# Spreading a Toeplitz build over the steps, dropping the setup barrier, moving a residual convolution, and decoding from another engine's normalisation

## The diff under test

Four things change. (1) The setup block with its barrier is gone: its loads, constants and weights stand in the first half's block, with semaphore waits at the first use, VectorE's share of the weights behind step -3. (2) The sync engine's Toeplitz transfers are issued a few in each step, behind that step's own; the second half's weights are loaded in step 14. (3) The residual convolution and the scale stand at the head of the second half's block, on other PSUM banks; `toep` therefore stays allocated. (4) `xd` is gone: decoding and mask read Pool's `xn`, which for the last group is made for each unit as soon as its variance is known.

```diff
-        with nc.Block() as block:                     # setup: loads, constants, weights
-            @block.sync
-            ...
-                eng.wait_ge(s_w, 16 * len(loads))
             @block.sync
             def _(eng):
+                load_x(eng, 0)
+                for dst, src in loads:
+                    eng.dma_start(dst, src, allow_slow_non_contiguous=True).then_inc(s_w, 16)
+                for u in range(1, XB):
+                    load_x(eng, u)
...
-                def toeplitz():
-                    for h in range(HEADS):
-                        eng.dma_start(band[h]..., toep[:, 0:2, :, :]...).then_inc(s_band, 16)
-                    eng.wait_ge(s_band, 16 * HEADS)
-                    for h in range(HEADS):
-                        eng.dma_start(diagonal, res_k[h].partition_broadcast(TOK)).then_inc(s_band, 16)
-                    eng.wait_ge(s_band, 32 * HEADS)
-                    for h in range(HEADS):
-                        eng.dma_start(toep[:, h, :, :], band[h]...).then_inc(s_toep, 16)
+                def toeplitz(u):
+                    if 0 <= u < HEADS // 2:
+                        for h in range(2 * u, 2 * u + 2):
+                            eng.dma_start(band[h]..., toep[:, 0:2, :, :]...).then_inc(s_band, 16)
+                    elif HEADS // 2 <= u < HEADS // 2 + HEADS:
+                        h = u - HEADS // 2
+                        eng.wait_ge(s_band, 16 * HEADS)
+                        eng.dma_start(diagonal, res_k[h].partition_broadcast(TOK)).then_inc(s_band, 16)
+                    elif NU - 4 <= u < NU - 1:
+                        eng.wait_ge(s_band, 32 * HEADS)
+                        for h in range(HEADS)[3 * (u - NU + 4):3 * (u - NU + 4) + 3]:
+                            eng.dma_start(toep[:, h, :, :], band[h]...).then_inc(s_toep, 16)
...
-                toeplitz()
-                n_late = late_loads()
-                steps(eng, run)
+                def run_and_load(u, *rest):
+                    run(u, *rest)
+                    toeplitz(u)
+                    return late_loads() if u == NU - 2 else 0
+                n_late = steps(eng, run_and_load)
...
                 def conv(u, par, tap):                # TensorE, first half
                     if tap == 0:
                         since(eng, s_pad, u)
+                        if u == 0:
+                            eng.wait_ge(s_scaled, 1)
...
+                def run_and_scale(u, *rest):          # VectorE, first half
+                    run(u, *rest)
+                    if u == -FRONT:
+                        weights()                     # what the setup block did, behind s_w
...
-                for h in range(HEADS):                # TensorE, end of the first half
-                    residual(h)
-                    if h == 5:
-                        scale()
...
+                for h in range(HEADS):                # TensorE, head of the second half
+                    residual(h)
+                    if h == 1:
+                        scale_by_row()
+                    if h == 4:
+                        scale_spread()
+                eng.wait_ge(s_gx, 5)
                 begin(0, range(4))
+                for a in range(2):
+                    eng.wait_ge(s_resd[a], HEADS)
...
-        at_end = Plan(..., norm (10, 13), whole (12, 12), ...)
+        at_end = Plan(..., whole (9, 12), ...)
...
-                def norm_t2(g, un):                   # VectorE, second half
-                    nth(eng, s_br, g, 2, un)
-                    for t in range(UT):
-                        ins = eng.tensor_scalar(xd[:, un, t, :], t2[:, un, t, 0:44], bmv[:, un, t, 0:1],
-                                                brs[:, un, t:t + 1], ALU.subtract, ALU.mult)
-                    ins.then_inc(s_xd, 1)
...
                 def decode(g):
-                    nth(eng, s_xd, g, 2, 1)
-                    ... both(xd[:, :, :, 16:44]) ...
+                    nth(eng, s_xn, g, 2, 1)
+                    ... both(xn[:, :, :, 16:44]) ...
...
                 def norm_whole(g, un):                # Pool, second half
                     nth(eng, s_br, g, 2, un)
+                    if g > 0:
+                        eng.wait_ge(s_mk, 2 * g)
```

More of the change, by code:

```diff
@@ L122, in build @@
         ones = sb("ones", [P, P])
+        toep = sb("toep", [P, HEADS, 2, TOK])
         mhalf = sb("mhalf", [P, 8])
@@ L208, in load_x @@
             eng.dma_start(xs[:, u % XB, :, :], x_v[u]).then_inc(s_x[u % XB], 16)
-        with nc.Block() as block:
-            @block.sync
[L212 to L217, removed]
-                eng.wait_ge(s_w, 16 * len(loads))
[L220 to L297, removed]
@@ L367, in res_bank @@
         def res_bank(h, a):
-            return (ps_x, ps_c[0], ps_t, ps_q)[2 * (h % 2) + a]
+            return bank[4 + 2 * (h % 2) + a]
         def stored(eng, pair_sem, u, par, back=0):
@@ L381, in at @@
             def at(s):
-                run(s, s % 2, *(0 <= s + ahead < NU for ahead in (FRONT, 2, 1, 0, -1)))
-            for s in range(-FRONT, NU):
-                at(s)
+                return run(s, s % 2, *(0 <= s + ahead < NU for ahead in (FRONT, 2, 1, 0, -1)))
+            return sum(at(s) or 0 for s in range(-FRONT, NU))
         with nc.Block() as block:
@@ L452, in group_mean @@
                     since(eng, s_mv, u)
+                    if u == 0:
+                        eng.wait_ge(s_made, 11)
                     since(eng, s_wd, u, FRONT + 1)
@@ L501, in project_q @@
                     since(eng, s_nts, u)
+                    if u == 0:
+                        eng.wait_ge(s_scaled, 2)
                     since(eng, s_l2, u, 1)
@@ L616, in run @@
                         attn3_by_token(u, 1)
-                def residual(h):
-                    for a in range(2):
-                        if h >= 2:
-                            eng.wait_ge(s_resd[a], h - 1)
-                        eng.matmul(res_bank(h, a)[:, :], toep[:, h, a, a * P:(a + 1) * P],
-                                   v_of_head(h, a), start=True, stop=False,
-                                   skip_group_check=True)
-                    low, high = slice(0, CT), slice(P - CT, P)
-                    for a, rows, cols in ((0, low, high), (1, high, low)):
-                        ins = eng.matmul(res_bank(h, a)[cols, :],
-                                         toep[rows, h, 1 - a, a * P + cols.start:a * P + cols.stop],
-                                         v_of_head(h, 1 - a, rows), start=False, stop=True,
-                                         skip_group_check=True)
-                        ins.then_inc(s_res, 1)
@@ L635, in scale, with biases @@
-                def scale():
-                    eng.wait_ge(s_gx, 1)
-                    eng.transpose(ps_w[0:1, 0:P], gmx[:, 0:1], ident[:, :])
-                    eng.transpose(ps_w[0:1, P:2 * P], gmx[:, 1:2], ident[:, :]).then_inc(s_gp, 1)
-                    eng.wait_ge(s_gx, 4)
-                    eng.matmul(ps_w[:, 2 * P:2 * P + 1], ones[0:1, :], gmx[0:1, 5:6], start=True, stop=True).then_inc(s_gp, 1)
-                steps(eng, run)
-                eng.wait_ge(s_toep, 16 * HEADS)
+                def biases():
+                    eng.wait_ge(s_w, 16 * len(loads))
+                    eng.wait_ge(s_zero, 2)
+                    for i in range(2):
+                        eng.matmul(ps_q[:, i:i + 1], wqkv[:, i * C:(i + 1) * C], bcol[:, 0:1], start=(i == 0), stop=True,
+                                   skip_group_check=True)
+                    eng.matmul(ps_t[:, 0:C], bcols[:, :], wqkv[:, 2 * C:3 * C], start=True, stop=True).then_inc(s_bias, 1)
@@ L645, in _, with run_and_bias @@
+                def run_and_bias(u, *rest):
+                    run(u, *rest)
+                    if u == -FRONT:
+                        biases()
+                eng.wait_ge(s_made, 8)
+                steps(eng, run_and_bias)
                 column_sums(NU - 1, (NU - 1) % 2)
                 attn3_v(NU - 1, (NU - 1) % 2)
-                for h in range(HEADS):
-                    residual(h)
-                    if h == 5:
-                        scale()
             @block.vector
@@ L804, in run @@
                         add_t(u + 2, par)
-                def copy_residual(h):
-                    eng.wait_ge(s_res, 2 * h + 2)
-                    eng.tensor_copy(v_of_head(h, 1),
-                                    res_bank(h, 1)[:, :].rearrange("p (i d) -> p i d", d=D)).then_inc(s_resd[1], 1)
-                def scale():
-                    eng.wait_ge(s_csd, NU)
-                    eng.tensor_reduce(gmx[:, 0:1], rs_all[:, :, :], AX.XY, ALU.max)
-                    eng.tensor_reduce(gmx[:, 1:2], cs_all[:, :, :], AX.XY, ALU.max).then_inc(s_gx, 1)
-                    eng.wait_ge(s_gp, 1)
-                    eng.tensor_reduce(gmx[0:1, 2:3], ps_w[0:1, 0:P], AX.X, ALU.max)
```

(165 more changed lines are left out.)

15 lines of the change are left out of this document (6 added, 9 removed).

## What the kernel has to compute

```python
x = x + conv3x3_in_8_groups(group_norm(x, 32 groups))        # NHWC, SAME
t = tokens(x)
a = layer_norm(t)                       # and again inside, with gain and shift
q, k, v = heads(a_normed @ w_qkv)       # q scaled by 16 ** -0.5
q_l, k_l = means of q and k over 4 neighbouring tokens
attn1, attn2, attn3 = softmax(q k_l), softmax(q_l k_l), softmax(q_l k)
z = attn2.T / (max row sum * max column sum)                 # over everything
for _ in range(6):
    az = attn2 @ z
    z = 0.25 * z @ (13 I - az @ (15 I - az @ (7 I - az)))
out = attn1 @ z @ (attn3 @ v) + conv_along_tokens(v, res_k)  # 33 taps, by head
t = t + a * omega + out @ w_out + b_out
b = layer_norm(t)
# a 7-layer net of width 40 on nibbles decoded from columns 16:44 of b
t = t + b + 2 * one_hot(net results) * mask(b[0], b[1])      # columns 32:52
```

## Where the time went without the edit

| what | value |
|---|---|
| time, median of 3 runs | 858.26 us (857.17 to 858.72) |
| the profiled execution: time, and its span | 859.86 us, 858.1 us |
| busy: PE, DVE, ACT, POOL | 772.4, 611.7, 423.6, 292.2 us |
| mean granted TensorE clock | 0.965 of full speed |
| PE busy in 0 to 10, 10 to 20 us | 0.08, 4.42 us |
| PE busy in 40 to 50 us | 4.70 us |
| PE busy in 340 to 360 us | 13.54 us |
| PE and DVE busy in 420 to 835 us | 398.85 and 318.37 us |
| PE busy in 835 to 858 us | 12.36 us |

### Profiler output for the unedited kernel

One profiled execution on the slowest core, in us unless ns is written; L12 is line 12 of the kernel. 1 busy time (PEld: TensorE's weight loads), 2 busy tenths in 40 slices (PEclk: granted clock), 3 DMA queues, 4 the chain that ended last, 5 costly groups with the idle time before them and its releaser, 6 DMA issues.

```text
span 858.1 us, 35481 instructions
## 1 busy us (share of the span) xinstructions
PE 772.4 (90%) x15290; PEld 572.1 (67%) x15290; DVE 611.7 (71%) x2222; ACT 423.6 (49%) x937; POOL 292.2 (34%) x489
## 2 busy tenths in 40 slices
PE   2769989898999969699999999999999999999785
PEld 1436656566666643498887787877877877877652
DVE  4358877787788761478887696796786876876852
ACT  1135544555455542164546636556455456456353
POOL 2345665456655640100321322122132122212223
PEclk9879999999999989899999999999999999999788
DMA  5321211112111100201010020110110100000001
GB/s 162 73 73 54 62 39 39 39 52 63 40 39 51 40 25 15 67 12 40 16 28 15 15 65 3 40 41 3 43 37 15 48 20 15 28 15 16 26 2 50
DMA packets 50759, 32.67 MB, mean 38 GB/s; under 512 B 23468, under 2 KB 44460, under 8 KB 50604
## 3 DMA queue, kind: packets, MB, share of 16 engines
q1 hardware_dynamic: 50604, 30.41, 12.2%
HBM read 15.46 MB, written 15.21 MB: 36 GB/s over the span
## 4 chain that ended last, share of the span: by engine, by line
PE 40%; DVE 14%; issue 2%; ACT 1%; SPq 0%; DMA 0%; DVEq 0%; POOL 0%
PE psum L1172 19%; PE psum L1293 8%; PE psum L1216 3%; PE psum L1225 3%; DVE dt L1448 2%; PE psum L1237 2%; DVE mx L1476 2%; DVE wblk L1460 1%; PE psum L1253 1%; DVE st L1437 1%; PE psum L1289 1%; PE psum L1272 1%; DVE e L1480 1%; DVE xd L1524 1%; DVE dt L1449 1%
## 5 line engine op out<-in xcount | busy, mean ns | idle before, releaser
L1172 PE MATMUL psum<-st 64*64 64x80 f32 x3072 | 123.4, 231 | 2.7 <-DVE st L1440 2.6
L1172 PE MATMUL psum<-dt,s2c 64*64 64x80 f32 x3072 | 124.2, 232 | 0.0
L1172 PEld LDWEIGHTS psum<-st 64*64 64x64 f32 x3072 | 111.3, 133 | 15.1 <-issue 8.9
L1172 PEld LDWEIGHTS psum<-dt,s2c 64*64 64x64 f32 x3072 | 111.3, 133 | 10.7 <-issue 4.8
L1359 ACT ACTIVATE s2c<-psum 128x256 f32<-128x256 f32 x192 | 71.5, 384 | 80.2 <-PE psum L1172 79.3
L1448 DVE SCALAR_TENSOR_TENSOR dt<-st,psum 128x256 f32<-128x256 f32 x192 | 79.0, 411 | 17.7 <-ACT s2c L1359 17.7
L478 PE MATMUL psum<-pad,wconv 64*64 64x256 f32 x1152 | 78.4, 410 | 2.0 <-issue 1.9
L1366 ACT ACTIVATE st<-psum 128x256 f32<-128x256 f32 x160 | 60.1, 385 | 32.3 <-PE psum L1172 29.9
L1657 POOL TENSOR_TENSOR brs<-bve,mhalf 128x4 f32<-128x4 f32 x16 | 16.5, 1029 | 160.8 <-DVE bve L1515 160.8
L1466 DVE TENSOR_TENSOR st<-psum,et 128x64 f32<-128x64 f32 x160 | 34.4, 222 | 49.4 <-ACT st L1366 44.1
L1373 ACT ACTIVATE e<-e 128x512 f32<-128x512 f32 x64 | 40.0, 626 | 54.4 <-DVE e L1480 54.4
(11 more groups left out here) (198 smaller groups left out, 1599.1 us busy)
## 6 DMA issues: line engine op xcount, KB each, us to landing
xs<-in_x SPq DMA_DIRECT2D x16, 256.0 KB, 3.0
q_dram<-qsb SPq DMA_DIRECT2D x16, 256.0 KB, 2.0
a_dram<-a_st SPq DMA_DIRECT2D x16, 256.0 KB, 2.2
aw<-a_dram SPq DMA_DIRECT2D x64, 64.0 KB, 2.4
b_q<-q_dram SPq DMA_DIRECT2D x16, 256.0 KB, 2.7
out<-fin SPq DMA_DIRECT2D x8, 512.0 KB, 3.2
band<-toep SPq DMA_DIRECT2D x8, 288.0 KB, 3.3
toep<-band SPq DMA_DIRECT2D x8, 256.0 KB, 3.9
```

What stands on the lines that cost most here:

```text
L1172: ins = eng.matmul(ps_p[q][r, i * SG:(i + 1) * SG], lhs[r, un, pr.start + i, 0:LM], rhs[r, un, pr.start + i, :], start=True, stop=True, sk ...
```

## Measured

New time over old: 1.0197, so slower.

The changed kernel takes 878.5 us (median of 4 runs, 874.6 to 881.23) against 858.49: a ratio of 1.0197 (95% interval 1.0162 to 1.0232), slower by 2%. The forecast was 837 us.

What follows compares the result with a forecast made beforehand. The change was to act where TensorE stands still and, in the second half, on VectorE in the chain at each turn's start: 7 + 6.5 + 5 + 5 - 2 = 21.5 us off 858.3, so 837 us, 829 to 846.

Steps and rivals of the forecast that it cites:

- way to be slower: Toeplitz transfers hold up 12 steps, 8 decodings wait for Pool, 2 us each: adds 40, 877 us; slower had chance 0.04.
- Start: Before the first convolution: without the barrier, unit 0's normalisation runs under the weight loads; convolution near 12.5, 7 us off.
- Step 0: First half: unit 3's x load, now following the first q store, lands about when wanted; 6.5 us off.
- Between the halves: TensorE's 5.28 us wait for attn2 is covered by the eight heads' residual products; 5 us off.
- Turns of the second half: Seven groups lose VectorE's 0.93 us pass for their second unit, mostly on the chain of waits; 5 us off.
- End: Last group: nothing hides Pool's pass, 3.14 us in place of VectorE's 1.09; adds 2 us.

## Review

### Why the prediction was wrong

It forecast 837 us as a sum of five terms, and the kernel took 878.5. All five went the way that they were said to go, though two of them by other amounts; together they took 22.9 us off, against 21.5 in the forecast. The step that failed is a term that the sum does not have: the prediction let the Toeplitz transfers stand "beside every x load" at no cost, and named their delay, about 2 us in each of 12 steps, only as an unlikely way to be slower.

The main cause: in twelve steps the Toeplitz transfers are issued between the step's last store and the next step's x load, in the same queue. The x load then lands 4.9 us after its issue in the median instead of 3.0, and TensorE waited for it 29.1 us in 11 waits, against 0.9 before. With the stops the granted clock fell: over fourteen steps it was 0.90 instead of 0.98, and the same products took 17.8 us more busy time. Those steps took 42.7 us more in all, and the whole stretch from step 0 to the first half's end 44.3. With nothing changed but the order, the Toeplitz transfers behind the x load, the kernel took 848.25 us, 0.9823 of the kernel before; in the fourteen steps the clock was 0.97, the waits for x were 0.7 us, and 32.3 of the 42.7 us were gone. With the spreading alone put into the kernel before, it took 896.28 us, 1.04 of it.

What the trace of before could have told: in one step the x load is issued at 67.90, lands 3.0 us later, and its transposes begin at 70.94. A load that lands just as it is wanted shows no wait; its slack has to be read from issue, landing and first use. Here it was zero, as in eight of the twelve steps, so what is put ahead of the load idles TensorE. The prediction looked at this distance for unit 3 only, where it found the load "early enough to land about when it is wanted", and did not ask it of the twelve loads that follow.

The Trainium skill, in "DMA: Bandwidth & Descriptors", section "Queues, rings and completion order", says that the sync engine's transfers share one ring on each DMA engine and that descriptors are consumed in ring order. The trace agrees: 4.9 us to landing behind the Toeplitz transfers, 3.0 again with the x load in front. The Trainium skill's "TensorE: Matmul & The Clock Gate", section "HAM oscillation — how this bites in real kernels", tells of a kernel that waits for a DMA after each tile and so starts each tile at the lower clock. The trace agrees in kind: a step with a wait of 3.3 us for x had a mean clock of 0.85 and 19.36 us of TensorE's busy time, a step of the kernel before 1.00 and 16.22.

The prediction's own way to be slower was priced short in one part and long in the other. It put 24 us on held-up loads (2 us in each of 12 steps) and 16 on decodings that wait for Pool (2 us in each of 8), and ended at 877 us. That is near what was measured, but by the wrong sum, so by luck. The twelve steps lost 3.6 us each, 42.7 in all, as 17.8 us of slower products came on top of the waits. The second part did not come: only the last group's decoding waited for Pool, 4.37 us.

The five terms:

- Start, 7 us off for the barrier: the first convolution came 7.6 us sooner.
- Step 0, the step whose products wait for unit 3's x, 6.5 us off for an x load no longer behind all Toeplitz transfers: 7.0. The two hang together: with the transfers back at the head and all else as changed, the start's gain was waited away for x (18.19 us of waiting, unit 3's transposes at 52.48 us, against 52.27 before), and the kernel took 850.45 us, 0.9867 of before.
- Between the halves, 5 us off for the wait on attn2: 7.5. Beyond the wait, the first products on attn2 no longer run piecemeal behind their loads: from the first of them to the first iteration's product it is 2.26 us instead of 4.43.
- Turns of the second half, 5 us off for VectorE's pass: 4.7.
- End, 2 us on for Pool's slower pass: 3.9. From the last variance to the decoding's start it took 4.54 us instead of 2.42, 2.1 more, as forecast; the first operation then took 1.45 us instead of 0.39, and from there to the end TensorE was busy 13.42 us instead of 12.36, at a granted clock of 0.72 instead of 0.83.

Open: with the x load in front, the fourteen steps are still 10.4 us longer than before. TensorE stands 16.2 us there on issue, that is with no data outstanding, against 6.7 before. With the scatters left out as well it stands 8.8 us, and the steps get 6.3 of the 10.4 back. Of the other 4 the trace shows only that TensorE stands 2.1 us more on issue and is busy 2.4 us more than before; the cause stays open.

### What to carry to other kernels

Before putting a transfer into a queue that feeds each step of a loop, read the slack of the load that will stand behind it (issue, landing, first use), not its wait: a load without slack shows none. Put background transfers right behind the tight load, as far as can be from the next one; here moving that one call was worth about 30 us. Read the granted clock beside the waits, as a stop of TensorE inside a steady loop can cost twice: here 24.9 us more of idling went with 17.8 us of slower products. It need not: with the x load in front, 8.2 us more of idling went with 2.2.

### What the runs showed of the hardware

A small transfer can hold the queue longer than a large one. In the changed kernel the scatter of 33 KB, in rows of 33 taps of 4 bytes, landed 5.6 us after its issue in the median, the zero transfer of 288 KB in 3.4 us. The eight steps behind one scatter took 20.7 to 23.0 us and the four behind two zero transfers 18.0 to 23.1, against 17.3 to 20.0 before: 34.0 us more in the eight and 8.8 in the four.

TensorE's instruction stream can stop while such a scatter moves. With the Toeplitz transfers behind the x load, a run of products of one line broke off for 4.89 us with no data outstanding, some 2.5 us after a scatter was issued; the timeline has it as

```profile
108.25 1.25 PE L490 MATMUL psum<-v_all,e3t 128*32 128x33 f32 x125 [0.33 <-ACT e3t L809]
114.40 0.32 PE L490 MATMUL psum<-v_all,e3t 128*32 128x33 f32 x3 [4.89 <-issue]
```

The kernel before has a break in the same operation, of 2.01 us. Such stops go with the fetch of the program. The page of the profile lists a queue of instruction packets (in the changed kernel 121, 1.98 MB), and the traces hold each packet's time. In the break above, one packet of 16 KiB ran from 112.14 to 113.08 us, begun as the scatter's last packets ended, and the products went on at 114.40. In the traces of all seven kernels, each of the 32 stops on issue of over 0.9 us in the fourteen steps ended 1.2 to 1.5 us after such a packet did. Most packets have no stop behind them: the kernel before has 33 in these steps, and 4 such stops. The Trainium skill's "Runtime: NRT & Kernel Launch", section "Instruction fetch mechanics", says that each sequencer fetches its program through a DMA queue of its own. The traces agree in so far as the stops end behind those packets. That a transfer in flight delays the fetch fits the times of the packets but is not shown: no run changes the fetch alone, the traces do not say whose program a packet holds, and the changed kernel's longest stop, of 3.81 us, fell behind zero transfers and an x load.

VectorE's first operation of the last decoding took 1.45 us instead of 0.39 in the changed kernel, where Pool's addition of 128x512 began 0.07 us ahead of it; the median over the groups stayed at 0.38. No run separates the two.
